# Item blocks of a pairwise-interaction kernel: one matmul of 128 columns, or two of 64 side by side

**Profiler page.** The page is one execution under the profiler, slowest core; times in us unless marked ns, Lnnn a source line. Parts: engine busy times, 40 slices in busy tenths (PEclk is TensorE's granted clock), DMA queues, the critical chain, the costliest instruction groups (busy, mean ns, idle before and its releaser), DMA issues.

```text
span 224.3 us, 5401 instructions
## 1 busy us (share of the span) xinstructions
PE 199.1 (89%) x1504; PEld 132.4 (59%) x1504; DVE 177.5 (79%) x216; ACT 158.9 (71%) x1217; POOL 153.8 (69%) x223
## 2 busy tenths in 40 slices
PE   0006759999999999999999999999999999999996
PEld 0005535465747675756657575877678766675583
DVE  7000443769999999999999999999999999999510
ACT  0023000029999899999999998999989999797121
POOL 4777777777777777777777777777785885885000
PEclk9999985999999999999999999999999999999999
DMA  3899999998221321111111111111100000000000
GB/s 63 172 193 193 205 179 211 201 207 192 64 57 44 79 78 28 29 26 31 26 31 25 32 25 32 23 31 26 29 7 4 1 4 0 0 4 0 0 0 0
DMA packets 40921, 14.34 MB, mean 64 GB/s; under 512 B 37820, under 2 KB 38332, under 8 KB 40893
## 3 DMA queue, kind: packets, MB, share of 16 engines
q1 hardware_dynamic: 33916, 9.51, 23.1%
q0 software_dynamic: 4096, 4.20, 9.0%
q10 hardware_dynamic: 2880, 0.30, 1.2%
HBM read 14.00 MB, written 0.00 MB: 62 GB/s over the span
## 4 chain that ended last, share of the span: by engine, by line
PE 76%; POOL 8%; issue 6%; DVE 6%; DMA 3%; ACT 0%; DVEq 0%
PE slots L575 24%; PE slots L636 24%; PE z_ps L664 12%; POOL gathered L369 8%; PE slots L596 4%; PE slots L688 4%; PE slots L703 3%; PE slots L694 3%; DMA gathered<-in_tbl,ids_sb 2%; DVE products L484 2%; DVE rows L507 2%; DMA ids_sb<-in_ids 1%; DVE row_sums L520 1%; DVE products L490 1%; PE slots L711 1%
## 5 line engine op out<-in xcount | busy, mean ns | idle before, releaser
L369 POOL DMA_INDIRECT gathered<-in_tbl,ids_sb x128 | 120.9, 945 | 40.0 <-issue 36.3
L423 ACT ACTIVATE rows<-rows 128x64 f32<-128x64 f32 x584 | 139.7, 246 | 3.5 <-DVE rows L507 3.3
L423 ACT ACTIVATION_READ_ACCUMULATOR rows<-rows 128x1 f32 x584 | 112.1, 192 | 0.0
L507 DVE TENSOR_TENSOR rows<-slots,gathered 128x1024 f32<-128x1024 f32 x63 | 74.9, 1216 | 1.0 <-PE slots L636 0.6
L636 PE MATMUL slots<-weights,e_pairs 64*128 64x256 f32 x512 | 65.6, 388 | 0.6 <-DVE products L484 0.4
L484 DVE TENSOR_TENSOR products<-slots,e_pairs 128x1024 f32<-128x1024 f32 x45 | 53.9, 1217 | 13.2 <-PE slots L575 12.9
L575 PE MATMUL slots<-e_pairs,weights 64*128 64x256 f32 x448 | 64.2, 410 | 0.0
L636 PEld LDWEIGHTS slots<-weights,e_pairs 64*128 64x128 f32 x512 | 47.8, 187 | 14.5 <-issue 10.8
L575 PEld LDWEIGHTS slots<-e_pairs,weights 64*128 64x128 f32 x448 | 43.1, 196 | 17.2 <-issue 13.6
L490 DVE TENSOR_TENSOR products<-slots,e_pairs 128x512 f32<-128x512 f32 x38 | 24.3, 682 | 18.8 <-PE slots L575 18.8
L384 POOL TENSOR_TENSOR rows<-rows 128x256 f32<-128x256 f32 (+4 forms) x75 | 29.7, 396 | 9.3 <-DVE rows L507 2.4
(11 more groups left out here) (39 smaller groups left out, 66.7 us busy)
## 6 DMA issues: line engine op xcount, KB each, us to landing
weights<-in_L_rec_w SPq DMA_DIRECT2D x48, 128.0 KB
gathered<-in_tbl,ids_sb POOLq DMA_INDIRECT x128, 2.4
weights<-in_L_rec_w SPq DMA_DIRECT2D x10, 64.0 KB
weights<-in_L_rec_w SPq DMA_DIRECT2D x6, 96.0 KB
w_sb<-in_W_top SPq DMA_DIRECT2D x1, 512.0 KB
w_sb<-in_W_top SPq DMA_DIRECT2D x32, 2.0 KB
w_sb<-in_W_top SPq DMA_DIRECT2D x24, 4.0 KB
weights<-in_L_rec_w SPq DMA_DIRECT2D x10, 32.0 KB, 2.2
```

The lines of the kernel that those rows point to most:

```text
L369: pool.indirect_dma_start(out=gathered[:, t, x % GATHER_RING, f, :], out_offset=None, in_=tables[2 * m + f], in_offset=bass.IndirectOffset ...
L423: last = nc.scalar.activation(of, of, ACT.Copy, accum_out=row_sums_of(u)[:, t, k:k + 1])
L507: nc.vector.tensor_tensor(to, both_slots(s).rearrange("p o (t k) -> p o t k", t=TILES), fields.unsqueeze(1).broadcast_to((P, 2, TILES, 4 * ...
```

**Timings so far.**

| what | value |
|---|---|
| time, median of 3 runs | 225.85 us (225.74 to 227.19) |
| time of the profiled execution | 226.89 us |
| its span in the profile | 224.3 us |
| TensorE (PE) busy | 199.1 us, 89% |
| weight loads (PEld) busy | 132.4 us, 59% |
| VectorE (DVE) busy | 177.5 us, 79% |
| ScalarE (ACT) busy | 158.9 us, 71% |
| GpSimd (POOL) busy | 153.8 us, 69% |
| share of PE in the chain that ended last | 76% |
| item blocks (L575), busy | 64.2 + 10.1 us, 512 instructions |
| duos (L636), busy | 65.6 us, 512 instructions |
| sums (L664), busy | 30.8 us, 256 instructions |

**Computes.**

```python
e = jnp.stack([tbl_0[ids[:, 0]], ..., tbl_31[ids[:, 31]]], axis=1)   # 512 x 32 x 64
p = e[:, ids_x, :]                                                  # all pairs x < y, 496 of them
q = e[:, ids_y, :]
pw = jnp.einsum('bpi,pij->bpj', p, w)                               # w: 496 x 64 x 64
z = jnp.einsum('bpj,bpj->bp', pw, q)
h = jnp.concatenate([z, dense_ctx], axis=1)                         # 512 x 512
h = jnp.maximum(h @ W_top1 + b_top1, 0.0)                           # 512
h = jnp.maximum(h @ W_top2 + b_top2, 0.0)                           # 256
y = h @ W_top3
```

**Modification.** A block was one matmul into 128 partitions of its slot. It becomes two, one for each of its two pairs: the first has the weights of pair (i, j) and writes partitions 0 to 63, the second those of (i, j+1) and writes 64 to 127. Both read the same moving data. With the two halves of the rows this gives four tiles of 64 by 64. Duos, sums and everything else stay as they are, and so does the list that orders them.

```diff
             def block(s, odd, c, weights_of, fields):
 
-                return nc.tensor.matmul(slot(s, odd)[:, HALF * c:HALF * c + HALF],
-                                        weights_of.rearrange("k p l -> k (p l)"), fields, start=True, stop=True)
+                for j in range(2):
+                    last = nc.tensor.matmul(slot(s, odd)[64 * j:64 * j + 64, HALF * c:HALF * c + HALF],
+                                            weights_of[:, j, :], fields, start=True, stop=True)
+                return last
```

**After the run.** The edit cost 2.0% of the run time.

The kernel with the change took 231.02 us (median of 4 runs, 230.91 to 231.49), the kernel before 225.8 us beside it. The ratio is 1.0195 with a 95% interval of 1.0157 to 1.0234. The loss is clear; whether it is above 2% is not. The ratios given here are estimates that go with their intervals, and not the quotients of the two medians, which is 1.023 here. Two later sets of the kernel before have medians of 226.58 and 226.67 us, so a part of the 5.2 us between the medians is scatter of the kernel before. The span of the profiled execution went from 224.3 to 228.5 us, with a granted clock of 1.00 from 60 us on in both.

The account below looks back on a forecast made before the run. The prediction took TensorE and VectorE as both full from about 60 us on; 39 shape changes add 4.3 to 5.9 us on TensorE, of which 3 to 4 us reach the end, giving 229.5 us, range 225.5 to 235.

Parts of the forecast that it names:

- Four tiles in place of two bring no speed: TensorE's columns in item blocks: twice the instructions on twice the tiles, 16 in 0.86 us instead of 8, so no gain.
- Twice the instructions and loads cost nothing: TensorE's instruction rate in item blocks: one every 54 ns is not too fast, as 16 short ones took 0.57 us.
- The price of a change of shape: At 39 places where items and duos are neighbours: 0.11 to 0.15 us each, 4.3 to 5.9 us more on TensorE.
- the lower end of the price: 0.11 us per shape change, from 8 instructions right behind another shape taking 0.97 us instead of 0.86.
- The upper end, 0.15: 0.15 us per shape change, from the loss of the sums where the shape changes in the kernel before.
- a third vanish in TensorE's waits for VectorE: An estimate: a third of TensorE's added time falls where it waited for VectorE anyway; 3 to 4 us reach the end.
- The strongest other outcome: The strongest way to end not slower: VectorE alone sets the pace, TensorE's hidden gaps take up all drains; 226 us.

**Why the prediction was right, and where it was off.**

**The cause.** TensorE makes the pairs in two ways, which alternate: as items (L575 of the kernel before) and as duos (L636). They used to share the tile shape 64x128. With the item blocks in 64x64 tiles, each of the 39 places where an item and a duo are neighbours became a change of shape, at which TensorE all but empties before it goes on. That is the main cause of the loss from 225.8 to 231.02 us, and it is shown: with only those items split that have no duo beside them between two other kinds of work, the ratio to the kernel before was 1.0002; with only those split that do, 1.0158; with the duos alone split it was 1.0143; and with both in 64x64 tiles, so that no new change of shape was left, it was 0.9955, with the most instructions of all.

**Four tiles in place of two bring no speed.** Forecast and right. A block of 128 columns cut into two of 64 streams its 256 moving columns twice, in twice as many tiles. Without a change of shape an item took 0.86 us as 8 instructions and 0.86 us as 16, the latter in the kernel with every item and duo in 64x64.

**Twice the instructions and loads cost nothing.** Forecast and right: an instruction every 54 ns with its own weight load was kept up, and 28 of the 64 items split alone moved the time by 0.02%, inside an interval of 0.25% either way.

**The price of a change of shape was too low.** The prediction took 0.11 to 0.15 us for one, 4.3 to 5.9 us for 39. The chain of waits of the kernel after shows what a group costs between two other shapes (start, us, what):

```profile
67.09 1.02 PE slots L576 x16
70.58 1.89 PE slots L576 x32
91.78 2.75 PE slots L576 x48
107.49 1.06 PE slots L638 x8
102.32 1.93 PE slots L638 x16
115.03 2.79 PE slots L638 x24
```

That is 0.86 to 0.87 us for each 16 instructions of an item (L576) or 8 of a duo (L638), and on top of it 0.16 us for a group of items and 0.20 for a group of duos. The kernel before had 49 such groups, all in 64x128 tiles, and the kernel after has 40 in 64x128 and 48 in 64x64, 39 more. So TensorE got 15.9 us of borders in place of 9.8, 6.1 us more or 0.156 for each new one; the groups of items that stood alone even became cheaper by 0.04 us each. The step that was off was the reading behind the lower end of the price: the duo that took 0.97 us in place of 0.86 had a change of shape ahead of it but none behind it, and so showed only a part. The same duo with a change on either side takes 1.06. The upper end, 0.15, came from the sums, which have a change on either side, and was close.

**How much reaches the end.** The prediction let a third vanish in TensorE's waits for VectorE, as an estimate. That was close: 4.2 us of the 6.1 show in the span (224.3 to 228.5 us), 4.4 by the ratio. The waits are there in the trace: between 64 and 208 us TensorE waited for 2.5 us in the kernel before, 1.9 of them in seven waits that end just behind a VectorE instruction, and for 0.1 us in the same work after the change, and the 5.8 us of new borders in that stretch made it 3.4 us longer. The span also grew by 0.8 us ahead of that stretch, where the eight kernels differ by up to 1.5 us with no order in it by their changes of shape. But a share is the wrong picture: there were 2.5 us of waits to fill, some of them out of reach of a given border. With 21 of the changes of shape 1.9 us of waits vanished, with the other 18 alone 1.2, and with all 39 of them 2.4.

**The sum.** The forecast put 3 to 4 us on the kernel before and came to 229.5 us; 231.02 was measured, inside the range of 225.5 to 235. The mechanism is the forecast one. The low price accounts for about 0.7 us (6.1 in place of 5.1 us, two thirds of it reaching the end). The remaining 0.8 us is as large as the scatter of the kernel before between sets of runs: its median is 225.8 us in this comparison and 226.58 and 226.67 in the later ones.

**The strongest other outcome**, VectorE alone setting the pace at 226 us with all the new borders hidden in waits, did not come: the borders are 6.1 us and the waits were 2.5. Even with half of the changes of shape the kernel was slower, by 0.20% and 0.55% (by 0.6% and 0.8% in the span).

**What to carry to other kernels.**

Count a new tile shape by its seams, not by its instructions: work that keeps the array's columns busy costs the same in two tiles or four, but each new border between two shapes costs time in which the array runs out and the first load can't run ahead. Where two kinds of work alternate, give both the same shape; to price a seam, compare groups with a change on both sides with groups that have none. When two engines are both full, add up the waits that are left between them, from starts and not from busy time: that is the most that can hide a loss, here 2.5 us of 5.8, and what is beyond it arrives in full. A test with half of the change can therefore say too little about the whole.

**What the runs showed of the hardware.**

A group of matmuls with another tile shape on both sides costs 0.20 us on top of its columns with 64x128 tiles and 0.16 us with 64x64 ones, in float32 at the granted clock of 1.00 (2.4 GHz). At a border without one, the next group's first weights were loaded 0.22 us ahead of its first matmul; the Trainium skill, "TensorE: Matmul & The Clock Gate", The mechanism, tells of loads that are pulled ahead of matmuls in flight, and the trace agrees with it where the shape stays and shows no such lead where it changes.

The kernel with everything in 64x64 tiles was faster than the one before (ratio 0.9955, 0.9932 to 0.9978), a little more than the loss taken back. Its trace accounts for it: between the first sum after 63 us and the last duo it has 38 groups of items and duos as before, each with a border price of 0.16 in place of 0.20 us, so 6.2 us in place of 7.6, while the waits stayed (2.7 and 2.5 us); the stretch took 142.9 in place of 144.1 us. With only the items split that have no duo beside them the same saving is 0.3 us, too small to see in the times.

TensorE's busy share hides all this: it is 89% before and after, and 50.00 of 50 us from 150 to 200 us in both. VectorE's busy time in that stretch, down from 48.46 to 46.93 us, and the distances between TensorE's starts showed the loss.
